# Tile 0 of a three-layer interaction kernel: five product groups given to TensorE unsplit

### Which function is being tuned?

```python
x0 = xk = e                                   # [batch, 39, 16]
for idx, (W, b) in enumerate(params):         # three layers of 128 outputs
    z = jnp.einsum('bhd,bkd,hks->bsd', x0, xk, W) + b[None, :, None]
    z = jax.nn.relu(z)
    if idx != n_layers - 1:
        half = z.shape[1] // 2
        xk = z[:, :half, :]
        direct.append(z[:, half:, :])
    else:
        direct.append(z)
logit = jnp.sum(jnp.concatenate(direct, axis=1), axis=-1)
h = jnp.concatenate([logit, dense_ctx], axis=1)
h = jnp.maximum(h @ W_top1 + b_top1, 0.0)
h = jnp.maximum(h @ W_top2 + b_top2, 0.0)
y = h @ W_top3
```

### What was edited?

In tile 0, all three "s" groups of layer 0 and the first two of layer 1 are no longer split. VectorE writes their products to SBUF (three buffers in the not yet used half of `x0_pairs`), and TensorE multiplies them in float32 with the weights as they were loaded (`w_sb`). Layer 0's total goes to `acc[1]`, the idle matmuls to `acc[0]`. The order of groups in tile 0's layer 1 changes, 17 idle matmuls behind layer 0 become 10, and GpSimd's gathers for tile 2 are spread otherwise. Tile 1's loads, which overwrite the new buffers and the loaded weights, wait until TensorE has used all five. Other edits only renumber the semaphores' counts (`S_START`).

```diff
+FIRST_GROUPS = [[("d", 0, 2), ("d", 2, 2), ("d", 4, 2), ("p", 6, 1)],
+                [("d", 0, 2), ("d", 4, 2), ("p", 2, 2), ("s", 8, 2), ("p", 6, 2), ("s", 10, 2),
+                 ("p", 12, 2), ("s", 14, 2), ("p", 18, 2), ("s", 16, 2)]]
+WHOLE = [[(c, k) for what, c, k in groups if what == "d"] for groups in FIRST_GROUPS]
...
-FIRST_GATHERS = 5
-FIRST_GATHERS_AFTER = [(5, 6), (6, 7), (7, 8), (8, 9), (9, GJ)] + [(GJ, GJ)] * (P_TILE - 5)
+FIRST_GATHERS = 4
+FIRST_GATHERS_AFTER = [(4, 5), (5, 6), (6, 6), (6, 6), (6, GJ)] + [(GJ, GJ)] * (P_TILE - 5)
...
-FIRST_IDLE, SECOND_IDLE = (20, 14), 17
+FIRST_IDLE, SECOND_IDLE = (20, 14), 10
...
+        whole = [x0_pairs[:, 1, c:c + WIDE, :] for c in (16, 18, 14)]
...
             load_other(1, 1)
+            sp.wait_ge(whole_used, sum(W))
             for q in range(QUADS):
                 load_quad(1, 1, q)
...
-            for i in range(S[0]):
-                round_group(0, i, S[0], i - S[0], 0)
-
-            act.wait_ge(split_used, S[0])
+            act.wait_ge(plain_used, PL[0])
             act.wait_ge(direct01_free, 1)
-            relu(direct01[lower, :], acc[0][lower, :], 0, lower)
+            relu(direct01[lower, :], acc[1][lower, :], 0, lower)
...
-                for i in range(S[1]):
+                for i in range(W[1] if isinstance(t, int) and t == 0 else 0, S[1]):
                     round_group(1, i, s, i, parity)
...
+            def multiply_whole(layer, i):
+
+                c, k = WHOLE[layer][i]
+                g = W[0] * layer + i
+                if g >= len(whole):
+                    dve.wait_ge(whole_used, g + 1 - len(whole))
+                nc.vector.tensor_tensor(whole[g % len(whole)], x0_pairs[:, 0, c:c + k, :],
+                                        over_chunks(xk_ps[0][:, :], k), ALU.mult).then_inc(whole_ready, 1)
+
+            dve.wait_ge(dense_ready, H1 // P)
+            for i in range(W[0]):
+                c, k = WHOLE[0][i]
                 dve.wait_ge(quad_in[0][c // QUAD] if c % QUAD else pair_in[c // QUAD], QUAD_INC)
-                multiply(0, i, S[0], i - S[0], 0)
-                if i:
-                    rest(0, i - 1, S[0], i - 1 - S[0], 0)
-            rest(0, S[0] - 1, S[0], -1, 0)
+                multiply_whole(0, i)
...
                     dve.wait_ge(quad_in[parity][of_kind("s", 1)[i][0] // QUAD], quads)
+                    if first and i < W[1]:
+                        multiply_whole(1, i)
+                        continue
                     multiply(1, i, s, i, parity)
...
+                    if kind == "d":
+                        g += W[0] * layer
+                        pe.wait_ge(whole_ready, g + 1)
+                        for j in range(k):
+                            last = nc.tensor.matmul(out, w_sb[layer][:, c + j, :], whole[g % len(whole)][:, j, :],
+                                                    start=start, stop=False)
+                            start = False
+                        last.then_inc(whole_used, 1)
...
-            contract(0, 0, S[0], -S[0], PL[0], -PL[0], 0)
+            contract(0, 0, 0, 0, PL[0], -PL[0], 1, FIRST_GROUPS[0])
...
-                pe.wait_ge(acc_read[0], t + 1)
-                contract(1, parity, s, 0, p, 0, parity)
+                if not first:
+                    pe.wait_ge(acc_read[0], t + 1)
+                contract(1, parity, s, 0, p, 0, parity, FIRST_GROUPS[1] if first else GROUPS[1])
```

More of the change, by code:

```diff
@@ L76 @@
 S_TILE, P_TILE = sum(S), sum(PL)
+W = [len(groups) for groups in WHOLE]
+assert W[0] == S[0] and WHOLE[0] == of_kind("s", 0) and WHOLE[1] == of_kind("s", 1)[:W[1]]
+assert all([(c, k) for what, c, k in FIRST_GROUPS[layer] if what == kind] == of_kind(kind, layer)[skipped:]
+           for layer in range(2) for kind, skipped in (("s", W[layer]), ("p", 0)))
+S_START = -W[1]
 SPLIT_RING = 4
@@ L189, in build @@
         plain_ready, plain_used = sem("plain_ready"), sem("plain_used")
+        whole_ready, whole_used = sem("whole_ready"), sem("whole_used")
         acc_read = [sem(f"acc{i}_read") for i in range(3)]
@@ L222, in split_buffer @@
         def split_buffer(g, parity):
-            return (S[0] + g + parity * S_TILE) % SPLIT_RING
+            return (S_START + g + parity * S_TILE) % SPLIT_RING
         def psum_buffer(g):
-            return (S[0] + g) % PSUM_RING
+            return (S_START + g) % PSUM_RING
         def plain_buffer(g):
@@ L303, in refill @@
                 after_next = t + 2 if isinstance(t, int) else sp.snap(t + 2)
-                s = at(sp, t, S_TILE, S[0])
+                s = at(sp, t, S_TILE, S_START)
                 sp.wait_ge(x0_stored[parity], at(sp, half, STORED_INC, 2 * STORED_INC))
@@ L486, in _ @@
             number_rows(2, 0, STORED_INC)
-            for i in range(S[0]):
-                round_group(0, i, S[0], i - S[0], 0)
-            act.wait_ge(split_used, S[0])
+            act.wait_ge(plain_used, PL[0])
             act.wait_ge(direct01_free, 1)
-            relu(direct01[lower, :], acc[0][lower, :], 0, lower)
+            relu(direct01[lower, :], acc[1][lower, :], 0, lower)
             act.wait_ge(xk_in_psum[1], 1)
-            relu(xk_sb[lower, 0, :], acc[0][upper, :], 0, upper)
-            relu(xk_sb[upper, 0, :], acc[0][upper, :], 0, upper).then_inc(xk_in_sbuf[1], 1)
+            relu(xk_sb[lower, 0, :], acc[1][upper, :], 0, upper)
+            relu(xk_sb[upper, 0, :], acc[1][upper, :], 0, upper).then_inc(xk_in_sbuf[1], 1)
             act.wait_ge(xk_in_sbuf[1], 1)
@@ L499, in tile @@
             def tile(t, parity, half):
-                s = at(act, t, S_TILE, S[0])
+                s = at(act, t, S_TILE, S_START)
                 next_other = at(act, half, OTHER_INC, OTHER_INC * (1 + parity))
@@ L541, in _ @@
             all_tiles(act, tile)
-            evacuate2(TILES - 1, (TILES - 1) % 2, S_TILE * TILES)
+            evacuate2(TILES - 1, (TILES - 1) % 2, S_START + S[1] + S[2] + S_TILE * (TILES - 1))
             act.wait_ge(mlp_loaded, 16 * 4)
@@ L616, in _, with feed @@
             dve.wait_ge(xk_in_psum[0], 1)
-            for i in range(S[0]):
-                c, k = of_kind("s", 0)[i]
-                dve.wait_ge(quad_in[0][c // QUAD] if c % QUAD else pair_in[c // QUAD], QUAD_INC)
-                multiply(0, i, S[0], i - S[0], 0)
-                if i:
-                    rest(0, i - 1, S[0], i - 1 - S[0], 0)
-            rest(0, S[0] - 1, S[0], -1, 0)
-            def feed(layer, parity, feeding, used):
-                dve.wait_ge(split_used, used)
+            def multiply_whole(layer, i):
[8 more added lines that the diff above has]
+                c, k = WHOLE[0][i]
+                dve.wait_ge(quad_in[0][c // QUAD] if c % QUAD else pair_in[c // QUAD], QUAD_INC)
+                multiply_whole(0, i)
+            def feed(layer, parity, z, feeding):
                 for rows in (slice(0, HALF), slice(HALF, P)):
-                    last = nc.vector.tensor_scalar(xk_ps[parity][rows, :], acc[parity][feeding, :],
+                    last = nc.vector.tensor_scalar(xk_ps[parity][rows, :], z[feeding, :],
                                                    bias[feeding, layer:layer + 1], 0.0, ALU.add, ALU.max)
                 last.then_inc(xk_in_psum[layer + 1], 1)
-            feed(0, 0, slice(HALF, P), S[0])
+            dve.wait_ge(plain_used, PL[0])
+            feed(0, 0, acc[1], slice(HALF, P))
             def tile(t, parity, half):
-                s = at(dve, t, S_TILE, S[0])
+                s = at(dve, t, S_TILE, S_START)
                 quads = at(dve, half, QUAD_INC, QUAD_INC)
@@ L642, in tile @@
                     dve.wait_ge(quad_in[parity][of_kind("s", 1)[i][0] // QUAD], quads)
+                    if first and i < W[1]:
+                        multiply_whole(1, i)
+                        continue
                     multiply(1, i, s, i, parity)
-                    if i:
+                    if i > (W[1] if first else 0):
                         rest(1, i - 1, s, i - 1, parity)
@@ L665, in tile @@
                 if is_last(t):
-                    feed(1, parity, slice(0, HALF), s + S[1])
+                    dve.wait_ge(split_used, s + S[1])
+                    feed(1, parity, acc[parity], slice(0, HALF))
                 dve.wait_ge(xk_in_psum[2], t + 1)
@@ L676, in _ @@
             last = TILES - 1
-            rest(2, S[2] - 1, S[0] + S_TILE * last, S[1] + S[2] - 1, last % 2)
+            rest(2, S[2] - 1, S_START + S_TILE * last, S[1] + S[2] - 1, last % 2)
             sum_over_d(1, direct2, last, acc_read[2], TILES, direct2_free)
@@ L685, in _, with contract @@
             early_rows, late_rows = slice(0, BATCH - TB), slice(BATCH - TB, BATCH)
-            def contract(layer, parity, s, s_before, p, p_before, z_parity):
-                i = {"s": 0, "p": 0}
+            def contract(layer, parity, s, s_before, p, p_before, z_parity, groups):
+                i = {"s": sum(kind == "d" for kind, _, _ in groups), "p": 0, "d": 0}
```

(29 more changed lines are left out.)

### Where does the old version spend its time?

The page is one execution under the profiler, slowest core; times in us unless marked ns, Lnnn a source line. Parts: engine busy times, 40 slices in busy tenths (PEclk is TensorE's granted clock), DMA queues, the critical chain, the costliest instruction groups (busy, mean ns, idle before and its releaser), DMA issues.

```text
span 631.9 us, 7453 instructions
## 1 busy us (share of the span) xinstructions
PE 611.8 (97%) x2059; PEld 386.2 (61%) x2059; DVE 558.9 (88%) x510; ACT 349.7 (55%) x450; POOL 515.8 (82%) x324
## 2 busy tenths in 40 slices
PE   4699999999999999999999999999999999999998
PEld 1556566666666666666666666666666666666553
DVE  1489999999999999999999999999999999999662
ACT  3545647464565647465655647465655647465323
POOL 6676998989898998989898998989898998739060
PEclk9999999999999999999999999999999999999999
DMA  9688371917345371916445281826445281812000
GB/s 226 212 267 314 108 252 41 337 30 263 116 161 193 108 269 34 336 36 247 132 151 202 84 293 27 322 57 224 153 152 203 71 306 28 310 39 68 0 0 1
DMA packets 75245, 100.65 MB, mean 159 GB/s; under 512 B 15809, under 2 KB 30657, under 8 KB 75234
## 3 DMA queue, kind: packets, MB, share of 16 engines
q1 hardware_dynamic: 65536, 94.57, 43.3%
q10 hardware_dynamic: 4578, 4.66, 2.6%
q0 software_dynamic: 5120, 1.29, 1.8%
HBM read 94.10 MB, written 6.39 MB: 159 GB/s over the span
## 4 chain that ended last, share of the span: by engine, by line
PE 89%; DVE 4%; DMA 2%; ACT 2%; POOL 1%; issue 1%; SPq 0%; DVEq 0%; ACTq 0%
PE acc L699 40%; PE acc L708 31%; PE acc L713 16%; DVE split L593 2%; DVE prod_lo L602 2%; POOL gathered L330 1%; PE split L779 1%; DMA x_pairs<-x_scratch 1%; ACT xk_sb L448 1%; DMA gathered<-tables,rows_now 1%; PE split L720 1%; ACT prod_hi L443 0%; DMA x_scratch<-gathered 0%; DMA ids_sb<-ids 0%; PE xk_ps L784 0%
## 5 line engine op out<-in xcount | busy, mean ns | idle before, releaser
L339 POOL TENSOR_TENSOR plain<-x_pairs,xk_sb 128x1024 f32<-128x1024 f32 x144 | 341.3, 2391 | 51.0 <-ACT xk_sb L448 50.0
L443 ACT CAST prod_hi<-split 128x1024 fp32r<-128x1024 f32 x224 | 224.9, 1013 | 198.0 <-DVE split L593 197.4
L593 DVE TENSOR_TENSOR split<-x_pairs,xk_ps 128x1024 f32<-128x1024 f32 x224 | 273.3, 1227 | 19.9 <-DMA x_pairs<-x_scratch 4.9
L699 PE MATMUL acc<-plain,w_plain 128*128 128x512 f32 x608 | 284.3, 592 | 0.0
L602 DVE TENSOR_TENSOR prod_lo<-split,prod_hi 128x1024 fp32r<-128x1024 f32 x224 | 272.3, 1219 | 10.3 <-ACT prod_hi L443 10.3
L708 PE MATMUL acc<-prod_hi,w_lo 128*128 128x512 f32 x448 | 234.5, 523 | 5.2 <-ACT prod_hi L443 5.2
L330 POOL DMA_INDIRECT gathered<-tables,rows_now x160 | 153.8, 961 | 39.0 <-issue 33.8
L708 PE MATMUL acc<-prod_hi,w_hi 128*128 128x512 f32 x448 | 176.0, 393 | 0.0
L699 PEld LDWEIGHTS acc<-plain,w_plain 128*128 128x128 f32 x608 | 114.7, 189 | 88.6 <-issue 76.3
L713 PE MATMUL acc<-prod_lo,w_hi 128*128 128x512 f32 x448 | 140.2, 394 | 1.4 <-DVE prod_lo L602 1.2
L708 PEld LDWEIGHTS acc<-prod_hi,w_lo 128*128 128x128 f32 x448 | 84.4, 188 | 54.2 <-issue 38.6
(11 more groups left out here) (38 smaller groups left out, 72.4 us busy)
## 6 DMA issues: line engine op xcount, KB each, us to landing
x_pairs<-x_scratch SPq DMA_DIRECT2D x78, 1024.0 KB, 7.0
x_scratch<-gathered SPq DMA_DIRECT2D x16, 360.0 KB, 2.7
gathered<-tables,rows_now POOLq DMA_INDIRECT x160, 6.0
x_other<-x_scratch SPq DMA_DIRECT2D x32, 80.0 KB
x_pairs<-x_scratch SPq DMA_DIRECT2D x4, 512.0 KB, 6.2
x_other<-x_scratch SPq DMA_DIRECT2D x16, 96.0 KB
wt_sb<-wt ACTq DMA_DIRECT2D x2, 512.0 KB, 4.1
x_scratch<-gathered SPq DMA_DIRECT2D x16, 30.0 KB, 2.5
```

The lines of the kernel that those rows point to most:

```text
L339: nc.gpsimd.tensor_tensor(plain[:, plain_buffer(g), 0:k, :], x0_pairs[:, parity, c:c + k, :], over_chunks(xk[:, parity, :], k), ALU.mult). ...
L443: nc.scalar.copy(prod_hi[:, buf, 0:k, :], split[:, psum_buffer(g), 0:k, :]).then_inc(hi_ready, 1)
L593: nc.vector.tensor_tensor(split[:, psum_buffer(g), 0:k, :], x0_pairs[:, parity, c:c + k, :], over_chunks(xk_ps[parity][:, :], k), ALU.mult ...
L699: last = nc.tensor.matmul(out, w_plain[layer][:, g, j, :], plain[:, slot, j, :], start=start, stop=False)
```

### How fast was the old version?

| what | value |
|---|---|
| time, median of 3 runs | 634.63 us (634.32 to 634.86) |
| the profiled execution: its time, its span | 634.04 us, 631.9 us |
| TensorE busy / VectorE busy / GpSimd busy / ScalarE busy | 611.8 / 558.9 / 515.8 / 349.7 us |
| granted TensorE clock | 1.00 |
| chain that ended last | TensorE 89%, VectorE 4%, DMA 2% |
| L593, VectorE's product of two chunks (`split`) | 224 times, mean 1227 ns |
| L602, VectorE's subtraction (`prod_lo`) | 224 times, mean 1219 ns |
| L443, ScalarE's rounding (`prod_hi`) | 224 times, mean 1013 ns |
| L339, GpSimd's product of two chunks (`plain`) | 144 times, mean 2391 ns |
| L330, GpSimd's gather of rows | 160 times, mean 961 ns |

### Did it help?

Run time stayed within half a per cent, down by 0.44%.

The changed kernel takes 630.34 us (median of 7 runs, 629.03 to 631.80), the kernel before 633.53 us (7 runs, 632.20 to 634.86, of which three are those of the first table and four were taken beside the change). The ratio is 0.9956, with a 95% interval of 0.9943 to 0.9969: by it 2.8 us faster, between 2.0 and 3.6. Where this text gives a gain in time, it is worked out from such a ratio, and differs by some tenths from the differences of the medians. A second set of runs timed the same two kernels at 629.77 (6 runs) and 633.22 us (17 runs): ratio 0.9947 (0.9932 to 0.9962), 3.4 us. The profiled execution of the changed kernel has a span of 627.2 us and a time of 630.33 us.

A forecast was written before the change was run, and what follows sets the result against it. The prediction took VectorE's chain to bound tile 0 and TensorE to set the pace from about tile 1. Savings of 1.75 us in layer 0 and 2.45 us in layer 1 sum to 4.2 us, giving 630.4 us, range 629.6 to 631.8.

The forecast's parts named there:

- the sum, 4.2 us off 634.63: Ahead of tile 0's layer 2: layer 0's 1.75 us and layer 1's 2.45 us together start layer 2 4.2 us earlier, near 60.2.
- What shortens tile 0 moves everything behind it: Tile 0 is VectorE's chain, so what shortens it should move everything behind it; layer 2 should begin near 60.2.
- Layer 0, 1.75 us sooner: Tile 0's layer 0: with three unsplit groups the total is there near 35.7 instead of 37.47 us, 1.75 us earlier.
- Layer 1, 2.45 us sooner, as two subtractions of 1.22 us: Tile 0's layer 1: two subtractions fewer on VectorE, of 1.22 us each, save 2.45 us.
- Tile 1's loads are issued near 42 anyway: Tile 1's loads wait for TensorE's last use of a whole product, near 42 us, about when they are issued anyway.
- TensorE's own work would end barely in time: TensorE's 20.9 us of work from 38.6 ends at 59.5, before layer 2 near 60.2; a few tenths may be lost.
- GpSimd's gathers all done near 57: GpSimd's gathers in tile 0 are only moved and all done near 57 us, ahead of layer 2's operand.
- The way to a slower kernel, tile 0 held by TensorE or the loads from the start: Tile 0: no gain and 1.65 us of added TensorE work paid, 636.3 us; chance of slower by over 0.2%: 0.03.

### Why was the prediction right, and which terms were off?

The main cause of the gain is that tile 0 was held by VectorE and not by TensorE: before, TensorE began tile 0's layer 2 at 64.39 us after waiting 1.29 us for ScalarE's rounding of a VectorE product, and everything behind it, 567.5 us, followed at TensorE's pace, unchanged to 0.04 us by the change. Giving five groups to TensorE unsplit took five subtractions from VectorE and shortened the way there by 3.67 us (1.53 in layer 0, 2.14 in layer 1), although TensorE got about 1.65 us more to do. With VectorE given 2.35 us of dead work in layer 1, and all else as in the change, 1.61 of those 2.14 us were gone.

- *Time, 630.4 us, and the sum, 4.2 us off 634.63.* The time came out at 630.34. The sum was too large: in two executions of the change the way from the first product to layer 2 is 3.67 and 3.37 us shorter, and the times are 2.8 (2.0 to 3.6) and 3.4 us shorter. The kernel before ran at 633.2 to 633.5 us in the larger sets, not at 634.6. That the time agrees so closely is partly that chance. So is layer 2's start: 60.2 was forecast and 59.73 seen, but 0.99 us of that is an earlier arrival of the first data.
- *What shortens tile 0 moves everything behind it.* That held: from layer 2 on it took 567.47 us against 567.51, and the median spans are 631.0 us before, 627.2 and 626.95 after. But not all of it reached the time. In seven of the change's 13 executions the time is 2.6 to 3.6 us longer than the span, where the kernel before has 2.1 to 2.2 in each of 30; this took about 1 us of the gain there, and why stays open.
- *Layer 0, 1.75 us sooner.* Right in kind, 1.53 in the traces: from VectorE's first product to the use of layer 0's total it took 7.59 us where 7.35 were reckoned (35.7 - 28.35; the terms themselves add up to 35.6). TensorE began 1.28 us behind the first product, near what was reckoned. The three unsplit groups then took 5.25 us (28.64 to 33.89) instead of 3 x 1.72 = 5.16, and the one-chunk group, measured to its end, 1.02 instead of 0.86. Before, TensorE began 2.33 us behind the first product (30.68 - 28.35), as ScalarE's rounding stood between, and later waited 0.82 us for a subtraction. How much of the 1.53 us is due to the subtractions and how much to the roundings, no run separates. With layer 0 alone unsplit the kernel took 631.62 us against 633.22, by the ratio 1.5 us less.
- *Layer 1, 2.45 us sooner, as two subtractions of 1.22 us.* This is the mis-sized term: it measured 2.14 and, in a second execution, 1.85. VectorE in fact got 2.9 us free: it was ready for tile 1's first product 12.42 us behind the start of its operation that feeds layer 1 (47.37 - 34.95) instead of 15.32 (52.79 - 37.47). Of that, 2.53 us are two groups that had taken a product and a subtraction in turn, 2.46 us a pair, and became two products in 2.39 us (36.53 to 38.92); 0.18 us are a first wait for the rounding that fell away; the rest is spread over small gaps. But VectorE then waited 0.76 us, and 1.06 in the second execution, for a load that was not in the sum.
- *Tile 1's loads are issued near 42 anyway.* That held (42.84 us after the change), and it was the wrong moment to look at: what VectorE needs is the landing, at about 48.1 us, and with the shorter chain it came for it at 47.37. Before, it came at 52.79 and found the data there. The chain that ends with this load is made of GpSimd's gathers, the store and the load, and holds no subtraction, so that is where the gain of layer 1 was cut.
- *TensorE's own work would end barely in time.* It ended in time: it still waited 0.64 us for ScalarE ahead of layer 2, in the second execution 0.93.
- *GpSimd's gathers all done near 57.* They ended at 58.17 (57.23 + 0.94), and GpSimd's first product of layer 2 began at 58.20, 0.36 us behind its operand; TensorE took that product at 61.46, when it had been ready for about 0.9 us, so it cost nothing. It has little to spare: with tile 1's first load issued in two parts this product began at 59.02, and TensorE waited 0.17 us for it.
- *The way to a slower kernel, tile 0 held by TensorE or the loads from the start.* It did not come to pass, but the loads were close: they set the start of VectorE's work on tile 1's layer 0, for which it came 0.8 to 1.1 us before they had landed.

### What carries over to other kernels?

When TensorE sets the pace of a long run of equal tiles, look at the stretch before it does: there another engine may hold the start, and time taken from that engine moves the whole rest, even if it is paid with more TensorE work, until another operand comes last: here 2.9 us taken from VectorE in layer 1 moved it by 2.14. Before adding up the savings of such a chain, take each operand that it meets on the way and write down when its load lands, not when it is issued, against the time at which the faster chain will come for it. And read such a gain between marks inside the kernel: here the arrival of the first data differed by up to 1.7 us among six traces, half of what was to be measured.

### What did the runs show of the hardware?

A two-chunk group takes TensorE 1.72 us in float32 and 0.93 + 0.46 us as six fast matmuls, so a float32 chunk of 0.86 us costs 3.7 times one fast matmul of 0.93 / 4 = 0.23 us. The Trainium skill, on the page "FP8 and Floating Point Precision" in "TensorE Precision Notes", has true FP32 as four passes through the array; the ratio in this trace is near that, at 3.7.

TensorE's clock was not the same ahead of layer 0 in all executions of these kernels. The granted clock of an execution of the change with two products more on VectorE, by stretches (start and end, then the columns as above), and then its matmuls from the same stretch:

```profile
24.00:26.00 2.00, 1.48 (x6) 1.25 (x7) 0.00 (x0) 0.72 (x2) 1.70 (x2) 0.91 0.86 221
26.00:29.00 3.00, 3.00 (x9) 2.32 (x8) 1.56 (x2) 0.00 (x0) 2.02 (x3) 0.50 1.04 390
29.00:36.00 7.00, 7.00 (x19) 3.48 (x19) 2.51 (x3) 0.41 (x1) 3.40 (x4) 1.00 1.06 377
```

```profile
24.52 5.03 PE L769 MATMUL acc<-w_hi 128*128 128x512 f32 x14 [2.83 <-DMA x_other<-x_scratch]
29.38 5.31 PE L731 MATMUL acc<-x_pairs 128*128 128x512 f32 x12
```

TensorE had rested 2.83 us, and soon after it began again the clock went to 0.50, the level of 1.2 GHz; the 14 idle matmuls took 5.03 us. In the first trace of the change, after 1.89 us of rest and at a clock of 1.00 (2.4 GHz), they took 3.45. Layer 0, waiting in the same queue behind them, began at 29.38, 2.03 us behind VectorE's first product at 27.35 instead of 1.28 (28.64 - 27.36), and its part took 8.24 us instead of 7.59. This execution has a mean granted clock of 0.997. A mean below 1.000 stands beside 15 of the 30 later executions of the kernel before, whose spans are then 0.7 to 0.9 us longer in the median, and beside 2 of the 13 of the change; whether it is the same stretch in each of them, no trace shows. The Trainium skill, on the page "TensorE: Matmul & The Clock Gate" in Part 1, says that a clock gate takes the array from 2.4 to 1.2 GHz when it has been idle; this trace agrees on the two levels, with 1.00 ahead of the rest of 2.83 us and 0.50 behind it.
